# A GNN kernel on eight cores: the inverse square root of the first norm moved from GpSimd to ScalarE and VectorE, and the orders of all engines set anew

**Profile.** One profiled execution on the slowest core, in us unless ns is written; L12 is line 12 of the kernel. 1 busy time (PEld: TensorE's weight loads), 2 busy tenths in 40 slices (PEclk: granted clock), 3 DMA queues, 4 the chain that ended last, 5 costly groups with the idle time before them and its releaser, 6 DMA issues.

```text
span 80.8 us, 1910 instructions; the slowest of 8 cores (79.1 to 80.8 us)
## 1 busy us (share of the span) xinstructions
PE 75.0 (93%) x572; PEld 71.4 (88%) x572; DVE 63.8 (79%) x202; ACT 58.5 (72%) x163; POOL 43.8 (54%) x71
## 2 busy tenths in 40 slices
PE   4996499999999999999999999999999999999970
PEld 4995389999999999989999989999999999878850
DVE  0468588989688899787969788779798999998560
ACT  6150379999789898948888998898697774857910
POOL 4065403994850754703940952599663676776920
PEclk9999999999999999999999999999999999999999
DMA  1969999400000000000000000000000000000052
GB/s 20 193 149 267 312 301 331 182 9 4 0 4 0 0 0 8 4 0 0 0 0 0 8 0 0 0 0 12 0 0 0 0 0 0 0 0 8 0 182 78
DMA packets 2889, 4.19 MB, mean 52 GB/s; under 512 B 320, under 2 KB 1600, under 8 KB 2880
## 3 DMA queue, kind: packets, MB, share of 16 engines
q1 hardware_dynamic: 2736, 3.94, 16.9%
q10 hardware_dynamic: 144, 0.13, 0.5%
HBM read 3.55 MB, written 0.52 MB: 50 GB/s over the span
## 4 chain that ended last, share of the span: by engine, by line
PE 74%; DVE 9%; DMA 9%; issue 3%; SPq 3%; DVEq 0%
DMA wf<-w_first 9%; PE ps_p L244 6%; PE ps_p L254 6%; PE ps_t L227 5%; PE ps_t L208 3%; PE ps_in L288 3%; PE ps_in L283 3%; PE ps_in L284 3%; PE ps_hn L272 3%; PE ps_hn L273 3%; PE ps_hn L274 3%; PE ps_r L284 3%; PE ps_r L274 3%; PE ps_r L272 3%; PE ps_r L273 3%
## 5 line engine op out<-in xcount | busy, mean ns | idle before, releaser
L808 POOL TENSOR_TENSOR zh<-z_g,h 128x256 f32<-128x256 f32 x20 | 15.0, 749 | 13.1 <-ACT z_g L468 12.8
L801 POOL TENSOR_TENSOR h_lo<-h,h_hi 128x256 fp32r<-128x256 f32 x16 | 11.8, 739 | 9.2 <-ACT h_hi L456 9.1
L611 DVE SCALAR_TENSOR_TENSOR rhn<-ps_hn,wr,r_g 128x256 f32<-128x256 f32 x20 | 9.6, 480 | 1.8 <-ACT r_g L462 0.9
L462 ACT ACTIVATE r_g<-ps_r,b_rz 128x256 f32<-128x256 f32 x19 | 9.0, 474 | 2.2 <-PE ps_r L288 2.1
L468 ACT ACTIVATE z_g<-ps_z,b_rz 128x256 f32<-128x256 f32 x19 | 9.0, 475 | 2.0 <-PE ps_z L288 1.9
L618 DVE TENSOR_TENSOR ps_in<-ps_in,rhn 128x256 f32<-128x256 f32 x20 | 8.6, 429 | 1.2 <-PE ps_in L288 0.7
L473 ACT ACTIVATE ps_in<-ps_in,wr 128x256 f32<-128x256 f32 x20 | 8.9, 445 | 0.6 <-DVE ps_in L618 0.5
L604 DVE TENSOR_TENSOR p_lo<-ps_p,p_hi 128x256 fp32r<-128x256 f32 x20 | 8.4, 420 | 1.1 <-ACT p_hi L452 1.1
L624 DVE SCALAR_TENSOR_TENSOR ps_in<-z_g,ps_in 128x256 f32<-128x256 f32 x19 | 8.1, 425 | 1.1 <-ACT ps_in L473 0.9
L244 PE MATMUL ps_p<-edge,n_hi 128*128 128x256 f32 x40 | 8.6, 296 | 0.0
L452 ACT ACTIVATE p_hi<-ps_p 128x256 fp32r<-128x256 f32 x20 | 7.7, 386 | 1.2 <-PE ps_p L254 0.8
(11 more groups left out here) (148 smaller groups left out, 260.3 us busy)
## 6 DMA issues: line engine op xcount, KB each, us to landing
adjs<-adj SPq DMA_DIRECT2D x4, 256.0 KB, 7.1
adjts<-adj_t SPq DMA_DIRECT2D x4, 256.0 KB, 7.7
xs<-x SPq DMA_DIRECT2D x4, 128.0 KB, 4.2
out<-y SPq DMA_DIRECT2D x3, 128.0 KB, 1.7
wf<-w_first SPq DMA_DIRECT2D x1, 256.0 KB, 6.9
wm<-w_rest SPq DMA_DIRECT2D x1, 256.0 KB, 7.5
wt<-w_tail SPq DMA_DIRECT2D x1, 196.0 KB, 7.8
wr<-w_recur SPq DMA_DIRECT2D x1, 195.0 KB, 2.8
```

What stands on the lines that cost most here:

```text
L462: nc.scalar.activation(r_g[graph(k)][:], r_bank[k][:, 0:N], ACT.Sigmoid, bias=b_rz[:, 0:1]).then_inc(r_done, 1)
L611: nc.vector.scalar_tensor_tensor(rhn[c][:], ps_hn[:, 0:N], b_hh[:, 2:3], r_g[c][:], ALU.add, ALU.mult).then_inc(rhn_done, 1)
L801: nc.gpsimd.tensor_tensor(h_lo[c][:], h[c][:], h_hi[c][:].bitcast(F32), ALU.subtract).then_inc(h_lo_done, 1)
L808: nc.gpsimd.tensor_tensor(zh[c][:], z_g[c][:], h[c][:], ALU.mult).then_inc(zh_done, 1)
```

**Old kernel.**

| | before |
|---|---|
| time, median of 3 runs | 82.64 us (82.29 to 82.92) |
| time of the profiled execution | 82.59 us |
| its span, slowest core | 80.8 us (the cores 79.1 to 80.8) |
| granted TensorE clock of that core | 0.998 |
| TensorE busy | 75.0 us, 93% |
| VectorE busy | 63.8 us, 79% |
| ScalarE busy | 58.5 us, 72% |
| GpSimd busy | 43.8 us, 54% |

**Computes.**

```python
def _layernorm(x, axis=-1, eps=1e-05):
    m = jnp.mean(x, axis=axis, keepdims=True)
    v = jnp.var(x, axis=axis, keepdims=True)
    return (x - m) / jnp.sqrt(v + eps)

def gru_stack(x, adj, mask, weight, w_ih, w_hh, b_ih, b_hh):    # 5 layers
    A = (adj != 0).astype(x.dtype)
    h = x
    for l in range(weight.shape[0]):
        m = jnp.einsum('bnd,de->bne', h, weight[l])
        agg = jnp.einsum('bij,bid->bjd', A, m)
        h = _gru_cell(agg, h, w_ih, w_hh, b_ih, b_hh)   # gates r, z: sigmoid; candidate n: tanh
    return h * mask[..., None]

def conv(x, adj, weight, bias):
    d_inv_sqrt = (jnp.sum(adj, axis=-1) + 1e-05) ** (-0.5)
    adj_norm = d_inv_sqrt[..., :, None] * adj * d_inv_sqrt[..., None, :]
    return jnp.einsum('bnm,bmo->bno', adj_norm, jnp.einsum('bni,io->bno', x, weight)) + bias

h = jnp.maximum(_layernorm(x), 0.0)            # x: 32 graphs x 256 nodes x 128
x = x + gru_stack(h, adj, ...)
h = jnp.maximum(_layernorm(x), 0.0)
x = x + conv(h, adj, ...)
```

**Patch.** For graphs 0 and 1 ScalarE takes sqrt(variance + eps) and VectorE its reciprocal. ScalarE's first function is now Sqrt, and the table with Sigmoid is loaded ahead of the first Sigmoid of its list, `reset_gate(0)`; the function `load_sigmoid` is defined and not called. All five lists have new orders, of which the beginnings and ends are shown. The matmuls, their sizes and the loads stay as they are.

```diff
+        INVERSE1 = (5, 5, None, None)
...
-            warm_up(10); flip(0); warm_up(5); z_h(0); r_h(0); flip(1); unite(0); gather_hi(0)
-            gather_lo(0); hn(0); r_h(1); z_h(1); gather_hi(1); gather_lo(1); flip(2); z_p(0)
-            r_hi(0); r_lo(0); r_hi(1); new_p(0); z_p(1); gather_hi(2); r_lo(1); z_h(2)
-            gather_lo(2); flip(3); new_p(1); hn(1); gather_hi(3); gather_lo(3); r_h(2); unite(1)
+            warm_up(10); flip(0); warm_up(5); z_h(0); r_h(0); hn(0); flip(1); gather_hi(0)
+            gather_lo(0); unite(0); r_h(1); z_h(1); gather_hi(1); gather_lo(1); r_hi(0); z_p(0)
+            r_lo(0); new_p(0); flip(2); r_hi(1); z_p(1); gather_hi(2); r_lo(1); gather_lo(2)
+            z_h(2); new_p(1); flip(3); hn(1); r_h(2); r_hi(2); r_lo(2); z_p(2); unite(1)
+            gather_hi(3); new_p(2); gather_lo(3); z_h(3); hn(2); flip(4); r_h(3); r_hi(3); r_lo(3)
...
-            r_lo(19); z_h(19); z_p(19); new_p(19); flip_end(2); keep_up(2); conv_g(0); keep_up(1)
-            flip_last(0); keep_up(1); flip_last(1); conv_y(0); conv_g(1); conv_g(2); conv_y(1)
+            r_lo(19); hn(19); z_h(19); z_p(19); flip_end(2); conv_g(0); keep_up(2); keep_up(1)
+            conv_y(0); flip_last(0); flip_last(1); conv_g(1); conv_g(2); conv_y(1); conv_y(2)
...
         def _(act):
             act.wait_ge(const_done, 3)
-            nc.scalar.activation(spare_act[:], spare_act[:], ACT.Sigmoid)
+            nc.scalar.activation(spare_act[:], spare_act[:], ACT.Sqrt)
+
+            def root1(c):
+
+                act.wait_ge(norm1_by_dve[c], MOMENTS1[c])
+                nc.scalar.activation(ve1[c][:], mv1[c][:, 1, :], ACT.Sqrt, bias=eps[:, 0:1]).then_inc(root1_done[c], 1)
+
+            def load_sigmoid():
+
+                nc.scalar.activation(spare_act[:], spare_act[:], ACT.Sigmoid)
...
-            v_high(); first_n_hi(0); t_high(0); sum_adj(0, 0); first_n_hi(1); t_high(1); u_high(0)
-            p_high(0); norm1(2); first_n_hi(2); p_high(1); t_high(2); update_gate(0)
-            reset_gate(0); norm1(3); first_n_hi(3); update_gate(1); t_high(3); reset_gate(1)
-            p_high(2); candidate(0); sum_adj(1, 0); p_high(3); u_high(1); reset_gate(2)
+            root1(0); v_high(); first_n_hi(0); t_high(0); root1(1); first_n_hi(1); t_high(1)
+            p_high(0); u_high(0); norm1(2); first_n_hi(2); p_high(1); reset_gate(0); t_high(2)
+            update_gate(0); norm1(3); reset_gate(1); p_high(2); t_high(3); candidate(0)
+            update_gate(1); first_n_hi(3); reset_gate(2); update_gate(2); u_high(1); candidate(1)
...
+            def inverse1(c):
+                dve.wait_ge(root1_done[c], 1)
+                nc.vector.reciprocal(inv1[c][:], ve1[c][:]).then_inc(norm1_by_dve[c], 1)
+
             def norm1(c):
-                dve.wait_ge(inv1_done[c], 1)
+                dve.wait_ge(norm1_by_dve[c], INVERSE1[c])
...
-            stats1(0); moments1(0); add_eps(0); norm1(0); stats1(1); moments1(1); bias_rz()
-            add_eps(1); stats1(2); t_low(0); moments1(2); norm1(1); add_eps(2); negate_mean(2)
-            edges(0); first_n_lo(0); first_n_lo(1); t_low(1); edges(1); stats1(3); p_low(0)
-            u_low(0); moments1(3); edges(2); add_eps(3); negate_mean(3); p_low(1); first_n_lo(2)
+            stats1(0); moments1(0); inverse1(0); norm1(0); stats1(1); moments1(1); t_low(0)
+            inverse1(1); stats1(2); norm1(1); edges(0); first_n_lo(0); moments1(2); first_n_lo(1)
+            add_eps(2); negate_mean(2); t_low(1); edges(1); p_low(0); u_low(0); stats1(3)
+            moments1(3); bias_rz(); add_eps(3); p_low(1); negate_mean(3); edges(2); first_n_lo(2)
...
-            root1(0); v_low(); root1(1); root1(2); shift1_of(2); root1(3); shift1_of(3); join_h(0)
+            v_low(); root1(2); shift1_of(2); join_h(0); root1(3); shift1_of(3); join_h(1)
```

More of the change, by code:

```diff
@@ L113, in build @@
                              "n_done", "h_hi_done", "last_g_by_act"))
+        root1_done = by_graph("root1_done")
         nhi_first, h0_by_act, h2_by_act, g_done, y_scaled = (
@@ L385, in _ @@
             pe.wait_ge(warm_ready, 1)
-            warm_up(10); flip(0); warm_up(5); z_h(0); r_h(0); flip(1); unite(0); gather_hi(0)
-            gather_lo(0); hn(0); r_h(1); z_h(1); gather_hi(1); gather_lo(1); flip(2); z_p(0)
-            r_hi(0); r_lo(0); r_hi(1); new_p(0); z_p(1); gather_hi(2); r_lo(1); z_h(2)
-            gather_lo(2); flip(3); new_p(1); hn(1); gather_hi(3); gather_lo(3); r_h(2); unite(1)
-            r_hi(2); r_lo(2); hn(2); z_p(2); new_p(2); r_h(3); r_hi(3); flip(4); r_lo(3); z_h(3)
@@ L391, in _ @@
[L391 to L408, removed]
@@ L409, in _ @@
-            new_p(17); z_p(17); flip_end(0); r_h(18); r_hi(18); r_lo(18); hn(18); gather_hi(19)
-            gather_lo(19); new_p(18); z_h(18); z_p(18); flip_end(1); hn(19); r_h(19); r_hi(19)
-            r_lo(19); z_h(19); z_p(19); new_p(19); flip_end(2); keep_up(2); conv_g(0); keep_up(1)
-            flip_last(0); keep_up(1); flip_last(1); conv_y(0); conv_g(1); conv_g(2); conv_y(1)
-            conv_y(2); conv_g_last(1); conv_g_last(0); conv_y_last(1); conv_y_last(0)
+            warm_up(10); flip(0); warm_up(5); z_h(0); r_h(0); hn(0); flip(1); gather_hi(0)
@@ new lines, in _ @@
+            gather_lo(0); unite(0); r_h(1); z_h(1); gather_hi(1); gather_lo(1); r_hi(0); z_p(0)
+            r_lo(0); new_p(0); flip(2); r_hi(1); z_p(1); gather_hi(2); r_lo(1); gather_lo(2)
+            z_h(2); new_p(1); flip(3); hn(1); r_h(2); r_hi(2); r_lo(2); z_p(2); unite(1)
+            gather_hi(3); new_p(2); gather_lo(3); z_h(3); hn(2); flip(4); r_h(3); r_hi(3); r_lo(3)
+            z_p(3); gather_hi(4); flip(5); gather_lo(4); hn(3); new_p(3); r_h(4); unite(2)
+            gather_hi(5); r_hi(4); r_lo(4); z_h(4); hn(4); gather_lo(5); new_p(4); r_h(5); z_p(4)
@@ new lines, in _ @@
+            r_hi(5); flip(6); r_lo(5); new_p(5); z_h(5); hn(5); gather_hi(6); flip(7); z_p(5)
+            gather_lo(6); r_h(6); hn(6); z_h(6); r_hi(6); flip(8); gather_hi(7); gather_lo(7)
+            r_lo(6); new_p(6); gather_hi(8); z_p(6); gather_lo(8); r_h(7); r_hi(7); flip(9); hn(7)
+            z_h(7); z_p(7); gather_hi(9); r_lo(7); unite(3); new_p(7); r_h(8); r_hi(8); r_lo(8)
+            z_h(8); gather_lo(9); hn(8); z_p(8); r_h(9); flip(10); r_hi(9); new_p(8); r_lo(9)
+            hn(9); new_p(9); gather_hi(10); gather_lo(10); z_h(9); z_p(9); r_h(10); flip(11)
@@ new lines, in _ @@
+            r_hi(10); hn(10); z_h(10); r_lo(10); z_p(10); gather_hi(11); flip(12); new_p(10)
+            r_h(11); hn(11); gather_lo(11); z_h(11); gather_hi(12); flip(13); gather_lo(12)
+            z_p(11); r_hi(11); r_lo(11); gather_hi(13); new_p(11); unite(4); r_h(12)
+            gather_lo(13); r_hi(12); r_lo(12); hn(12); z_h(12); z_p(12); new_p(12); r_h(13)
+            flip(14); r_hi(13); r_lo(13); z_h(13); hn(13); gather_hi(14); flip(15); gather_lo(14)
+            z_p(13); r_h(14); new_p(13); r_hi(14); hn(14); gather_hi(15); r_lo(14); gather_lo(15)
@@ new lines, in _ @@
+            flip(16); z_h(14); z_p(14); new_p(14); r_h(15); gather_hi(16); gather_lo(16); flip(17)
+            r_hi(15); hn(15); r_lo(15); z_h(15); gather_hi(17); new_p(15); z_p(15); gather_lo(17)
+            r_h(16); flip(18); r_hi(16); r_lo(16); z_h(16); hn(16); z_p(16); new_p(16); flip(19)
+            r_h(17); r_hi(17); r_lo(17); gather_hi(18); hn(17); gather_lo(18); new_p(17); z_h(17)
+            flip_end(0); z_p(17); r_h(18); hn(18); r_hi(18); r_lo(18); gather_hi(19)
+            gather_lo(19); z_h(18); new_p(18); flip_end(1); z_p(18); r_h(19); new_p(19); r_hi(19)
@@ L415, in _ @@
+            r_lo(19); hn(19); z_h(19); z_p(19); flip_end(2); conv_g(0); keep_up(2); keep_up(1)
+            conv_y(0); flip_last(0); flip_last(1); conv_g(1); conv_g(2); conv_y(1); conv_y(2)
+            conv_g_last(1); conv_g_last(0); conv_y_last(1); conv_y_last(0)
         @block.scalar
@@ L511, in store @@
                 act.dma_start(out[c], y[c][:]).then_inc(stored, 16)
-            v_high(); first_n_hi(0); t_high(0); sum_adj(0, 0); first_n_hi(1); t_high(1); u_high(0)
-            p_high(0); norm1(2); first_n_hi(2); p_high(1); t_high(2); update_gate(0)
-            reset_gate(0); norm1(3); first_n_hi(3); update_gate(1); t_high(3); reset_gate(1)
-            p_high(2); candidate(0); sum_adj(1, 0); p_high(3); u_high(1); reset_gate(2)
-            candidate(1); update_gate(2); h_high(4); t_high(4); reset_gate(3); h_high(5)
@@ L518, in _ @@
[L518 to L535, removed]
@@ L536, in _ @@
-            relu_h2(2); copy_g(1); scale_y(0); copy_g(2); scale_last_h2(); scale_y(1)
+            root1(0); v_high(); first_n_hi(0); t_high(0); root1(1); first_n_hi(1); t_high(1)
+            p_high(0); u_high(0); norm1(2); first_n_hi(2); p_high(1); reset_gate(0); t_high(2)
+            update_gate(0); norm1(3); reset_gate(1); p_high(2); t_high(3); candidate(0)
+            update_gate(1); first_n_hi(3); reset_gate(2); update_gate(2); u_high(1); candidate(1)
```

(77 more changed lines are left out.)

**Outcome.** New time over old: 1.0105, so slower.

The changed kernel took 83.2 us, the median of 11 runs (82.88 to 83.68), beside 82.4 us for the kernel before (11 runs); the ratio is 1.0105, with a 95% interval of 1.0082 to 1.0127. It is slower by 1%, or about 0.9 us.

A forecast was written before the change was run, and what follows sets the result against it. The prediction took TensorE to bound the kernel, waiting last for the first weights, with a tail on VectorE and TensorE behind. It counted 0.6 us gained and 1.1 us lost, so 0.5 us slower: 83.1 us, range 82.1 to 84.0 us.

The forecast's parts named there:

- The sign: Whole kernel: slower, by 0.5 us; chances 0.18 faster by over 1%, 0.36 slower by over 1%.
- a change within 1%: Whole kernel: the time stays within 1% of the kernel before, chance 0.46.
- The norm is not on the path: First norm: transposed h comes perhaps 0.6 us sooner, but TensorE then idles longer for the adjacency and the weights.
- 0.6 us given back by the early hn product and gathers: TensorE's early idle stretch: hn product of unit 0 gives 0.36 us, graph 0's gathers perhaps 0.25 us.
- 1.1 us lost to the load: Load of 1.28 us before first reset gate, about 13.4 us: TensorE idles about 1.1 us before unit 2's z product.
- TensorE can't win it back: After the load: TensorE, busy throughout, can't win back the 0.5 us net loss later.
- The tail: End of the kernel, on VectorE and TensorE: the reordered tail may move the result by 0.3 us either way.
- The strongest other side: New order hides the load behind TensorE's ready work: the 0.6 us stay, the tail adds 0.4 us, 81.6 us.

**Why the prediction was right in its outcome, and where its steps missed.**

**The main cause.** The second table load of ScalarE, 1.28 us ahead of the first gate, made the kernel slower. With that load moved to an idle stretch and everything else kept, the kernel took 81.47 us, 0.7% faster than before, and not 83.2 us; with that load alone put into the kernel before, it took 83.63 us, 1.8% slower.

**The size and the sign.** The forecast was 83.1 us, from 0.6 us gained and 1.1 us lost; the time was 83.2 us. The sign was right. The gain came out about as forecast and the loss was 1.4 us, so the kernel became 0.9 us slower and not 0.5 us. That the time itself was met within 0.1 us is partly luck, as the forecast also started from 82.64 us where 11 runs gave 82.4 us. It had most weight on a change within 1%, and the measured ratio of 1.0105 lies just outside.

**The norm is not on the path: nothing speaks against it.** The power of 0.72 us was replaced by a square root of 0.30 us and a reciprocal of 0.17 us. The transpose of the first h started 2.02 us after the first statistics where it had started 2.63 us after them, 0.6 us sooner as foreseen; but TensorE then waited 0.61 us for the edges of graph 0. The new orders gave a ratio of 0.9931 with the new norm and a hidden load, and 0.9959 with the old norm, and these two are not told apart.

**0.6 us given back by the early hn product and gathers: the size held, the reason only in part.** With the new norm and the new orders and the load hidden, the kernel was 0.7% faster than before, or 0.6 us (0.3 to 0.8 us by the interval). With the new orders and the old norm it was 0.4% faster, or 0.3 us (0.1 to 0.6 us). But the forecast took the room for this from TensorE's wait of 1.11 us for the first weights, on a core that started on them at 10.03 us. The other seven started by 8.89 us and waited for them 0.3 us at most. The middle core of a run gained 0.4 us (79.75 to 79.38 us, averaged over runs), of which the shorter tail is 0.1 us. So meeting 0.6 us was in part luck, and how the gain splits into the hn product, the gathers and the norm is not shown.

**1.1 us lost to the load: the mechanism held, and this is the term that was mis-sized, at 1.4 us.** The load ran right behind the high half of p of unit 1, as foreseen, at 12.68 us and not 13.4; the high half of h of unit 2 followed it at 14.34 us (foreseen 15.1 to 15.6), and the z product behind it started at 15.23 us (foreseen 16.1). The whole picture lay 0.7 to 1.3 us earlier, on a core with earlier data, and the profile counts 0.79 us idle before that product (0.50 to 0.79 us over the cores) where 1.1 us was foreseen. But the loss did not end there. Compared with the kernel whose load is hidden, on cores that reach the gather of unit 2 at the same time (14.05 and 14.03 us), the changed kernel is 0.96 us late at the z product of unit 2 (15.23 against 14.27 us), 1.19 us at the second weight product (17.84 against 16.65 us), 1.63 us at the z product of unit 3 (19.75 against 18.12 us), and still 1.61 us late at the last regular transpose (70.16 against 68.55 us). The 0.44 us between the last two steps before 20 us is a VectorE operation that took twice its time, described below; the forecast had no term for it. The other cores show the same: from the z product of unit 2 to the last regular transpose all eight need 54.93 to 54.98 us in the changed kernel and 54.25 to 54.37 us with the load hidden, in the same order of products. So 0.6 to 0.7 us of the loss come only behind the place where the forecast stopped counting. By the ratios of whole runs the load costs 1.4 us in the new orders (1.0105 less 0.9931) and 1.5 us in the old ones (1.0182); the old orders with the new norm and its load were 1.1 us slower than before (1.0131).

**TensorE can't win it back: right.** It was busy 45.00 of 45.00 us from 20 to 65 us on the slowest core of each of these kernels, and the lag of 1.6 us at 20 us was there at 70 us.

**The tail: small, and in the other direction by a little.** From the last regular transpose to the start of the last product it was 8.17 us before and 8.04 us after (8.16 to 8.18 and 8.04 to 8.06 us over the cores), inside the 0.3 us allowed for it. The products of the tail did not all stay: TensorE's new order has one filler product (`keep_up`) fewer.

**The strongest other side, that the order hides the load (81.6 us): it didn't**, but the kernel with one more call, which asks for the new table in an idle stretch, took 81.47 us, close to the time named for that case. The tail did not add the 0.4 us that this time was added up from.

The trace agrees: Copy and Relu ran under the square root's table from 4.61 to 12.66 us with no load, Sigmoid brought one, and Tanh none. So the place of a switch is free anywhere between the last square root and the first sigmoid, and the choice is only which idle time it goes into.

**What to carry to other kernels.**

Here the cost of a table load on ScalarE was the cost of its place: 1.4 us ahead of the first gate, and nothing that the runs resolve six microseconds earlier. Before using a function of another table, find in the timeline an idle stretch of 1.3 us between the last use of one table and the first of the other, and ask for the new table there with an unused activation; left alone it landed ahead of the first real use, which here was where TensorE waited for ScalarE's work. And before pricing an early gap from the slowest core, look at the same instruction on the other cores: if its data came over 1 us later than theirs, as here, the gap is that core's and not the kernel's.

**What the runs showed of the hardware.**

**On ScalarE the load cost its own duration.** In the changed kernel it began 0.02 us after the activation before it had ended and the gate began 0.01 us after it (12.66, 12.68, 13.96, 13.97 us), so ScalarE lost 1.3 us. The Trainium skill, ScalarE: Activation LUTs, section What ACT_TABLE_LOAD costs, gives about 1.28 us for the load, with which the trace agrees, and about 1.38 us for a drain, together some 2.66 us. For the drain the measurement differs: no drain stands on either side of this load in the rows.

**A delay made two VectorE operations twice as long.** On all eight cores of the changed kernel the edges of graph 3 took 0.86 or 0.87 us and the low half n_lo of graph 3 took 0.85 or 0.86 us; with the load hidden the same took 0.42 to 0.50 and 0.42 us, on all eight. The timelines of the changed kernel, VectorE and GpSimd:

```profile
15.86 0.73 POOL L810 TENSOR_TENSOR h<-h_hi,h_lo 128x256 f32<-128x256 f32 x1
...
18.34 0.74 POOL L810 TENSOR_TENSOR h<-h_hi,h_lo 128x256 f32<-128x256 f32 x1
```

```profile
16.01 0.86 DVE L585 TENSOR_SCALAR edge<-adjs 128x512 fp32r<-128x512 f32 x1
...
18.51 0.85 DVE L603 SCALAR_TENSOR_TENSOR n_lo<-h,n_hi 128x256 fp32r<-128x256 f32 x1
```

and of the kernel with the load hidden:

```profile
15.07 0.92 POOL L810 TENSOR_TENSOR h<-h_hi,h_lo 128x256 f32<-128x256 f32 x1
...
17.30 0.95 POOL L810 TENSOR_TENSOR h<-h_hi,h_lo 128x256 f32<-128x256 f32 x1
```

```profile
14.96 0.44 DVE L585 TENSOR_SCALAR edge<-adjs 128x512 fp32r<-128x512 f32 x1
...
17.23 0.42 DVE L603 SCALAR_TENSOR_TENSOR n_lo<-h,n_hi 128x256 fp32r<-128x256 f32 x1
```

In the changed kernel GpSimd starts 0.15 and 0.17 us ahead of VectorE, keeps its 0.73 us, and VectorE's operation ends 0.28 us after it each time (16.59 to 16.87, 19.08 to 19.36 us). With the load hidden VectorE starts first by 0.11 and 0.07 us, keeps its 0.44 and 0.42 us, and it is GpSimd's operation that is stretched, to 0.92 and 0.95 us. Who starts first is served and the other waits, and a lag of about 1 us changed who that is. Where the starts lie only 0.01 or 0.02 us apart either can lose: with the old orders and the new norm VectorE's edges started 0.02 us ahead of GpSimd on one core and took 1.02 us, and started 0.01 us ahead on another and took 0.42 us. The Trainium skill, SBUF — State Buffer, section Who interferes with whom, says the same of the order of starts: VectorE and GpSimd share a port pair, a VectorE operation with two inputs in SBUF contends with a GpSimd operation that reads SBUF, and so does one in a mode that uses both ports, where the loser waits for the winner's whole instruction. The trace agrees in that the loser ends after the winner each time, by 0.28 us where it is VectorE's.

What the long operations cost can be read apart from the load in the two kernels with the old orders and the second load (the load alone, and the new norm in the old orders). On 14 of their 16 cores VectorE kept its 0.42 and 0.47 to 0.49 us, and TensorE needed 55.07 to 55.12 us from the z product of unit 2 to the last regular transpose. On the two cores where both operations took 0.95 to 1.02 us it needed 55.74 and 55.76 us, so they cost 0.65 us there. The 14 cores show that the load costs without them too: the kernel before needs 54.42 to 54.44 us for the same stretch. In the new orders no run has the load in this place without the long operations; that they are the step from 1.19 to 1.63 us is read from the timeline, where the second gather of unit 3 starts 0.05 us after n_lo has ended.
